# Two layers of a 16-channel product: second-layer row products copied in pairs of banks, and third-tile row spreads on GpSimd

## The edit

ScalarE makes one activation for two neighbouring groups of `q1`, from two neighbouring banks. For that `q1` has banks 0 to 3 in a fixed turn, and `q0` the rest (4 to 6, the last of them for groups below 28). Both groups of a pair share one count of the semaphore. GpSimd spreads `q1` from the first step of the third tile on, where it began with the sixth, and the last four loads of its factors are issued in the second tile's column stage instead of at the start of the third tile's loads.

```diff
--- before.py
+++ after.py
@@ -37,7 +37,8 @@
 SHARED_PAIRS = 28
 BANKS = 7
 TABLE_BANK = BANKS - 1
-LENDING = 24
+LENDING = 28
+PAIRED = 4
 RINGS = 2
 FIRSTS = RANK + 1
 DEPTHS = {"dve": 4, "pool": 3}
@@ -48,7 +49,8 @@
 EARLY_CHUNKS = 3
 WARMUPS = 28
 AT_ONCE = 8
-POOL_FROM = (2, 5)
+POOL_FROM = (2, 0)
+LATE_CHUNK = 9
 Q_LAG = 3
 K_LEAD = 0
 
@@ -109,7 +111,10 @@
         for group in some:
             tile, ph, n = group
             lent = ph[0] == "k" or n + Q_LAG * (ph == "q1") >= LENDING
-            b = min(range(BANKS - lent), key=lambda b: -1 if last_in_bank[b] is None else drain_place[last_in_bank[b]])
+            places = range(PAIRED if ph == "q0" else 0, BANKS - lent)
+            if ph == "q1":
+                places = [n % PAIRED]
+            b = min(places, key=lambda b: -1 if last_in_bank[b] is None else drain_place[last_in_bank[b]])
             bank_of[group], before_in_bank[group], last_in_bank[b] = b, last_in_bank[b], group
 
     lent_after = {}
@@ -126,10 +131,18 @@
 
         return ph in ("q0", "k1"), count_of[tile, ph, n]
 
+    def leads_pair(ph, n):
+        return ph == "q1" and n % 2 == 0
+
     count_of = {}
     for kinds in (("q0", "k1"), ("k0", "q1")):
-        for at, group in enumerate(g for g in drain_place if g[1] in kinds):
-            count_of[group] = at + 1
+        count = 0
+        for tile, ph, n in drain_place:
+            if ph in kinds and not leads_pair(ph, n):
+                count += 1
+                count_of[tile, ph, n] = count
+                if ph == "q1":
+                    count_of[tile, ph, n - 1] = count
 
     def backwards(tile, ph):
 
@@ -445,8 +458,6 @@
                             load_factors(sp, "pool", 7 + n)
                         if tile == 1:
                             load_factors(sp, "pool", own_items + 3 + n)
-                        if tile == 2 and own_items + 3 + free + n < len(items["pool"]):
-                            load_factors(sp, "pool", own_items + 3 + free + n)
                         load_x(tile + 1, coming[n], coming[n - 1] if n else None)
                     if tile == 0:
                         for i in range(7 + free, own_items + 3):
@@ -463,6 +474,9 @@
                     if n >= 2 and tile < LAST and n - 2 < CHUNKS - free:
                         sp.wait_ge(*evac_wait((tile, "k1", CHUNK_GROUPS * (n + 1))))
                         load_x(tile + 1, coming[free + n - 2])
+                    i = own_items + 3 + free + n - LATE_CHUNK
+                    if tile == 1 and n >= LATE_CHUNK and i < len(items["pool"]):
+                        load_factors(sp, "pool", i)
             for c in range(CHUNKS):
                 sp.wait_ge(stored[c], len(TILES) * 32)
 
@@ -551,9 +565,14 @@
             for some, leaving in zip(rounds, drains):
                 for group in leaving:
                     tile, ph, n = group
-                    if ph in ("k0", "q1"):
+                    if ph == "k0":
                         act.wait_ge(multiplied, max(finished(*group), finished(*read_before(*group))))
                         act.activation(tile_of(*group), products(*group), ACT.Copy).then_inc(act_evac, 1)
+                    if ph == "q1" and not leads_pair(ph, n):
+                        act.wait_ge(multiplied, finished(*group))
+                        act.activation(region(tile, ph)[:, :, (n - 1) * UNITS:(n + 1) * UNITS, :],
+                                       prod[:, bank(tile, ph, n - 1):bank(*group) + 1, :, :].rearrange(
+                                           "p k t (a w) -> p a (k t) w", w=SB), ACT.Copy).then_inc(act_evac, 1)
                 for tile, ph, n in some:
                     for stream, at in next_spreads(tile, ph, n - n % STEP_GROUPS):
                         for lanes in SHARES.get(n % STEP_GROUPS, ()):
```

## What the kernel has to compute

```python
wI = w + eye(16)
ret = einsum('BGMTS,GMN->BGNTS', x, wI)
hq = einsum('BGMTS,BTGIM->BGITS', x, qw1); ret += einsum('BGITS,BTGIM->BGMTS', hq, qw2)   # rank 2, by row
hk = einsum('BGMTS,BSGIM->BGITS', x, kw1); ret += einsum('BGITS,BSGIM->BGMTS', hk, kw2)   # rank 2, by column
ret = ret + x * qdd[row] + x * kdd[column]
```

## Where the time went without the edit

| what | value |
|---|---|
| median of 3 runs | 389.65 us (389.15 to 391.39) |
| the profiled execution | 388.51 us, span 386.7 us |
| spans of the 8 cores | 381.3 to 386.7 us |
| mean granted TensorE clock of the profiled core | 0.971 |
| busy: TensorE, VectorE, ScalarE, GpSimd | 334.0, 260.0, 224.7, 126.0 us |
| `q1` copies of ScalarE (128x512) | 128, mean 597 ns |
| DMA | 78.65 MB, mean 203 GB/s |

### One profiled run, no edit

One profiled execution on the slowest core, in us unless ns is written; L12 is line 12 of the kernel. 1 busy time (PEld: TensorE's weight loads), 2 busy tenths in 40 slices (PEclk: granted clock), 3 DMA queues, 4 the chain that ended last, 5 costly groups with the idle time before them and its releaser, 6 DMA issues.

```text
span 386.7 us, 18723 instructions; the slowest of 8 cores (381.3 to 386.7 us)
## 1 busy us (share of the span) xinstructions
PE 334.0 (86%) x8504; PEld 318.2 (82%) x8504; DVE 260.0 (67%) x349; ACT 224.7 (58%) x466; POOL 126.0 (33%) x144
## 2 busy tenths in 40 slices
PE   8889998889966797989994898999987998999991
PEld 8778897888856797979884897898876998889991
DVE  4598379864754769684774586884774897846672
ACT  1344569857754558686775466757774645564330
POOL 0357688871000066476400006840000233410000
PEclk9999999999998989899999899999998999999997
DMA  5999966654999966676799986543899045536998
GB/s 136 292 271 312 282 198 171 149 152 134 248 298 282 267 157 176 170 171 175 225 316 301 266 225 188 173 135 112 226 299 278 27 113 118 130 86 154 244 267 210
DMA packets 77806, 78.65 MB, mean 203 GB/s; under 512 B 8096, under 2 KB 73632, under 8 KB 77728
## 3 DMA queue, kind: packets, MB, share of 16 engines
q1 hardware_dynamic: 77728, 77.46, 72.4%
HBM read 43.89 MB, written 33.55 MB: 200 GB/s over the span
## 4 chain that ended last, share of the span: by engine, by line
PE 63%; issue 11%; DMA 10%; ACT 7%; POOL 3%; DVE 2%; SPq 2%; POOLq 0%; DVEq 0%
PE prod L639 56%; ACT ring_swap L543 5%; DMA outer<-x_tiles 5%; DMA pool_factors<-q_factors 5%; PE prod L590 4%; PE prod L611 2%; PE own_table L590 1%; DMA pool_factors<-k_factors 1%; ACT inner L556 1%; SPq L387 1%; POOL pool_factors L326 1%; SPq L354 1%; ACT outer L556 1%; DVE ring_own L496 1%; POOL pool_factors L328 1%
## 5 line engine op out<-in xcount | busy, mean ns | idle before, releaser
L639 PE MATMUL prod<-outer,ring_own 64*64 64x128 f32 x4096 | 270.3, 280 | 20.5 <-issue 15.8
L639 PE MATMUL prod<-inner,ring_swap 64*64 64x128 f32 x4096 | 268.5, 280 | 15.7 <-issue 15.5
L639 PEld LDWEIGHTS prod<-outer,ring_own 64*64 64x64 f32 x4096 | 258.6, 187 | 28.2 <-issue 24.6
L639 PEld LDWEIGHTS prod<-inner,ring_swap 64*64 64x64 f32 x4096 | 256.9, 187 | 20.4 <-issue 19.3
L527 DVE TENSOR_TENSOR outer<-prod,outer 128x512 f32<-128x512 f32 x128 | 87.3, 689 | 71.5 <-PE prod L639 71.1
L556 ACT ACTIVATE inner<-prod 128x512 f32<-128x512 f32 x128 | 77.2, 604 | 78.8 <-PE prod L639 78.6
L556 ACT ACTIVATE outer<-prod 128x512 f32<-128x512 f32 x128 | 75.5, 597 | 54.2 <-PE prod L639 54.0
L527 DVE TENSOR_TENSOR inner<-prod,inner 128x512 f32<-128x512 f32 x128 | 84.9, 686 | 29.3 <-PE prod L639 28.3
L326 POOL TENSOR_TENSOR pool_factors<-pool_factors 128x512 f32<-128x512 f32 x31 | 33.3, 1076 | 89.8 <-DMA pool_factors<-q_factors 86.4
L543 ACT ACTIVATE ring_swap<-prod,same_e 128x256 f32<-128x256 f32 x128 | 53.2, 483 | 14.3 <-PE prod L639 14.3
L496 DVE TENSOR_TENSOR ring_own<-own_table,same_e 128x1024 f32<-128x1024 f32 x32 | 38.9, 1216 | 10.2 <-PE prod L639 8.3
(11 more groups left out here) (25 smaller groups left out, 34.9 us busy)
## 6 DMA issues: line engine op xcount, KB each, us to landing
outer<-x_tiles SPq DMA_DIRECT2D x64, 512.0 KB, 6.3
out_tiles<-outer SPq DMA_DIRECT2D x128, 256.0 KB, 5.1
pool_factors<-q_factors SPq DMA_DIRECT2D x28, 280.0 KB, 5.9
outer<-q_factors SPq DMA_DIRECT2D x4, 280.0 KB, 11.6
pool_factors<-k_factors SPq DMA_DIRECT2D x6, 140.0 KB, 5.2
outer<-k_factors SPq DMA_DIRECT2D x2, 140.0 KB, 4.2
base_sb<-base SPq DMA_DIRECT2D x2, 8.0 KB, 2.6
```

The costliest lines, as they stand in the source:

```text
L639: last = pe.matmul(prod[there * HALF:(there + 1) * HALF, bank(*group), j, :], ring[stream][rows, at % RINGS, :, :, one - first_matrix(tile ...
```

## Measured

Change in run time: +1.2%.

The kernel became slower. Over 21 runs of each it took 393.39 us (median) against 388.92 us; the ratio is 1.0117, with a 95% interval of 1.0087 to 1.0147, so 3.4 to 5.7 us more. Five runs of the changed kernel, of 399.35 to 404.49 us, had cores with a clearly lower granted clock; the ratios in this document leave such runs out. The profiled execution took 392.77 us on the device.

What follows compares the result with a forecast made beforehand. In the row stages four rounds take about 4 us, with three engines near that. From 389.65 us, less 1.2 (ScalarE's row steps) and 0.8 (turns), plus 1.2 (banks), it forecast 388.8 us, between 385.5 and 392.0 us.

Steps and rivals of the forecast that it cites:

- the one on GpSimd: Third tile's rows: five more GpSimd spreads at 1.90 us each, ample in a 4 us step once factor rows are built earlier.
- TensorE's unnamed waits: Row stages: 31.3 us with TensorE waiting for nothing the profile shows, which no faster drain takes away.
- The pair copies: Second layer's row copies halved, 128 to 64, freeing 0.1 to 0.15 us of ScalarE a pair, some 8 us in all.
- the middle tiles: Second and third tiles' rows, with ScalarE near its limit: 12 steps gaining perhaps 0.1 us each, 1.2 us.
- the turns: Four turns from rows to columns: ScalarE no longer copies one group before the first column spread, about 0.2 us each, 0.8 us.
- The price of one copy: ScalarE's row copies: one over both banks estimated at 0.95 us, against 1.08 us for two single copies.
- The banks: First bank freed later, only two or three banks for first layer's rows: a loss of 0.3 us a tile, 1.2 us.
- The strongest way to a slower end: VectorE's spread starves TensorE of three banks, 0.15 us in each of 32 steps: 393.5 us; chance of any slower end 0.24.

## Afterwards

### Why the prediction was wrong

It forecast 388.8 us, 0.2% less than before and so nearly no change, and the kernel takes 393.4 us, 1.2% more. The main cause of the measured outcome is one wait of TensorE for GpSimd, 6.3 to 9.8 us on every core, at the start of the third tile's second-layer rows; in the kernel before, only two cores waited there, for under 3 us. That tile's row stage became 6.5 us longer, and a gain of 2.0 us in the last tile's hid part of it. GpSimd makes its spreads after all of its tables, in program order; the last four tables need factors whose first load is issued at 208 to 215 us, behind the stores of a column stage, and on the slowest core lands at 222 us; four tables at 3.6 us follow, and the spread that TensorE wants at 231.5 us is done at 238 us. With the same loads issued four chunks earlier and nothing else changed the kernel took 386.8 us, and the wait was gone from seven cores and 1.0 us on the eighth. With GpSimd's half of the change alone (its five more spreads and the moved loads, single copies, the old banks) it was there on all eight cores, at 3.9 to 10.2 us, and the time was 395.5 us.

- **The step that failed** is the one on GpSimd: "five more spreads go to GpSimd at 1.90 us each, ample in a 4 us step, once the factor rows are built earlier, as the moved loads let them be". The 1.90 us held (1895 ns), and so did "earlier" (the first load was issued some 17 us sooner). What was never put beside it is when the first spread is wanted: that moved forward too, by five steps. On core 5 the first spread began 13.7 us sooner and was wanted 17.7 us sooner, and the wait grew from 2.7 to 6.7 us. A rate was priced where a start time decides, and the wait was put at nothing. The page before showed that GpSimd's tables wait for loads of `q_factors`, 86.4 us over the whole run on core 0:

```profile
L326 POOL TENSOR_TENSOR pool_factors<-pool_factors 128x512 f32<-128x512 f32 x31 | 33.3, 1076 | 89.8 <-DMA pool_factors<-q_factors 86.4
```

- **TensorE's unnamed waits**, 31.3 us in all, were read as time in which it waits for nothing and which no change of this kind gives back. Such waits can hide another engine: with GpSimd's half alone the whole wait for the spread stood under that name, and so did the 3 us of the two cores before the change.
- **The pair copies** were put at 1.2 us in the middle tiles and 0.8 us at the turns, 2.0 us in all. Alone, with the new banks, they gave a ratio of 0.994 (0.9903 to 0.9978), about 2.3 us. That the two agree is luck, for the gain lies elsewhere: 2.0 us of it are in the fourth tile's rows, where GpSimd makes every spread and the prediction saw ScalarE far from its limit and nothing to gain. There the median step went from 4.02 to 3.76 us, and in a step of 3.76 us VectorE is never idle. In the second tile's rows, where the gain was placed, pair copies took 41.2 us and single copies in the same banks 40.9 us, against 42.3 us before. The price of one copy was off as well: 1.025 us for a pair where 0.95 us was estimated, and 1.08 us for two single ones, so a pair saves 0.05 us of ScalarE and not 0.1 to 0.15. The Trainium skill (ScalarE: Activation LUTs, "What ACT_TABLE_LOAD costs") gives an activation with immediate operands 186 ns plus 0.833 ns an element, and lets two in a row overlap by about 93 ns. By that rule 512 elements take 612 ns and 1024 take 1039 ns, and the trace agrees (597 and 1025 ns); a wide copy then saves one fixed cost less the overlap, an estimate of 93 ns from that page, where the traces show 55 (1.08 us for two copies less 1.025 us).
- **The banks** were charged with 1.2 us of loss. With the new banks and single copies the ratio was 0.9973 (0.9939 to 1.0007): no loss. With this charge the prediction's net gain was 0.8 us, where 2.3 us were measured.
- **The strongest way to a slower end** was said to be VectorE starving TensorE of its three banks, at 393.5 us. The time came out there by luck, not by that mechanism: with pair copies and these banks, and GpSimd as before, the kernel took 387.1 us and was faster.
- **The clock** was left out. Around the wait the granted clock of core 2 over ten microseconds was 0.67 where it was 1.00 in the kernel before, and on core 5 it was 0.50, which is 1.2 GHz, from 236 to 240 us, while TensorE stood still and came back. On core 2 it was 0.50 from 235 to 240 us, right after 6.4 us without a matmul. The Trainium skill (TensorE: Matmul & The Clock Gate, "Part 1: The HAM clock gate") says that the array has two levels of clock and is given the lower one when it has been idle; this trace agrees. What share of the loss this is was not separated.

GpSimd's half, put right, is worth little. With the loads early enough the third tile's rows took 38.7 us instead of 41.1 us, but the column stage that takes on the loads took 48.3 us instead of 46.0 us, and 386.8 us beside 387.1 us with pair copies alone is no difference.

### What to carry to other kernels

Before work is given to an engine whose work stands in a fixed order, as GpSimd's spreads stood behind its tables here, find what stands ahead of it there and when that can end: the last load's issue, landing, and the work queued behind it; the cost of the moved instruction says nothing on that. When a transfer is moved so that its user can start sooner, compare the two shifts, of the data and of the demand. An engine with idle time can still be worth fewer, merged drains: here one signal for two groups shortened a stage of 36.7 us by 1.4 us with the activations unchanged, for a reason that stays open. And a wait that the profile gives no cause is worth comparing with the ends of the other engines' instructions.

### What was not expected of the hardware

In the fourth tile's rows ScalarE is busy about half of the time (18.0 of 33 us), and still the median step lasted 4.0 us with a signal for each group and 3.8 us with one for each two, for the same matmuls and the same VectorE work. GpSimd's product of 128x1024 took 1.9 us both while VectorE stood still in the long wait and beside a VectorE at work, whose adds and spreads took 0.69 and 1.21 us all the while, so the two showed no slowing of each other here.
